# A decoder layer: projections in groups of twelve matmuls, turned keys loaded in two parts, context tiles requested earlier

**Profile.** The page is one execution under the profiler, slowest core; times in us unless marked ns, Lnnn a source line. Parts: engine busy times, 40 slices in busy tenths (PEclk is TensorE's granted clock), DMA queues, the critical chain, the costliest instruction groups (busy, mean ns, idle before and its releaser), DMA issues. The chain is left out here.

```text
span 1846.3 us, 28824 instructions
## 1 busy us (share of the span) xinstructions
PE 1448.3 (78%) x9682; PEld 1075.2 (58%) x9682; DVE 1055.3 (57%) x1863; ACT 991.3 (54%) x1952; POOL 774.7 (42%) x485
## 2 busy tenths in 40 slices
PE   3898888899856198588858879426899999999990
PEld 2677676777644044244324423316788889989990
DVE  4766575776536034134223432478688888888880
ACT  3555454555422066445635668104677777777770
POOL 2444343443430045134424500020476777767772
PEclk9998999999979599789979989555899999999996
DMA  5000000000021831850581192240799999999986
GB/s 203 1 24 12 24 12 24 12 24 18 12 89 57 143 63 47 134 140 24 99 152 58 46 137 58 95 163 15 219 291 272 277 291 293 300 274 284 293 191 120
DMA packets 132769, 230.51 MB, mean 125 GB/s; under 512 B 17657, under 2 KB 50681, under 8 KB 132160
## 3 DMA queue, kind: packets, MB, share of 16 engines
q1 hardware_dynamic: 102848, 155.70, 31.1%
q0 software_dynamic: 29248, 72.53, 18.0%
q10 hardware_dynamic: 576, 0.98, 0.2%
HBM read 164.50 MB, written 71.83 MB: 128 GB/s over the span
## 5 line engine op out<-in xcount | busy, mean ns | idle before, releaser
L934 ACT ACTIVATE stage<-xa_ring 128x1024 f32<-128x1024 f32 x256 | 246.7, 1031 | 80.0 <-PE xa_ring L1200 79.9
L911 POOL TENSOR_TENSOR xa_power<-xa_ms,xa_half 128x32 f32<-128x32 f32 x24 | 130.3, 5428 | 323.0 <-DVE xa_ms L1041 323.0
L273 POOL TENSOR_TENSOR sa_prob<-sa_prob,sa_rinv 128x1024 f32<-128x1024 f32 x64 | 121.3, 1896 | 241.2 <-DVE sa_rinv L436 241.2
L1558 POOL DMA_INDIRECT ex_xg<-xn,token x128 | 160.4, 1253 | 102.3 <-DVE ex_y L1688 54.6
L331 ACT ACTIVATE sa_prob<-sa_sc_ps,sa_nmax 128x256 f32<-128x256 f32 x256 | 118.0, 473 | 110.6 <-DVE sa_nmax L423 110.6
L72 PE MATMUL ex_ba<-ex_xh,ex_wh 128*128 128x256 f32 x512 | 150.4, 294 | 16.6 <-issue 14.3
L73 PE MATMUL ex_ba<-ex_xl,ex_wh 128*128 128x256 f32 x512 | 145.6, 284 | 0.0
L74 PE MATMUL ex_ba<-ex_xh,ex_wl 128*128 128x256 f32 x512 | 145.6, 284 | 0.0
L1212 PE MATMUL xa_out<-stage,xa_v 128*17 128x512 f32 x1024 | 138.6, 614 | 0.6 <-ACT stage L934 0.4
L1659 DVE TENSOR_TENSOR ex_wl<-ew_raw,ex_wh 128x1024 fp32r<-128x1024 f32 (+1 forms) x128 | 117.2, 957 | 37.0 <-ACT ex_wh L1602 36.4
L423 DVE TENSOR_REDUCE sa_nmax<-sa_sc_ps 128x2 f32<-128x512 f32 x128 | 82.9, 687 | 65.4 <-PE sa_sc_ps L568 65.4
(11 more groups left out here) (243 smaller groups left out, 4147.3 us busy)
## 6 DMA issues: line engine op xcount, KB each, us to landing
ew_raw<-in_L_ffn_gate_proj_dram SPq DMA_DIRECT2D x64, 384.0 KB
ew_raw<-in_L_ffn_up_proj_dram SPq DMA_DIRECT2D x64, 384.0 KB
turned<-stage SPq DMA_DIRECT2D x64, 256.0 KB, 2.8
ew_rawd<-in_L_ffn_down_proj_dram SPq DMA_DIRECT2D x64, 256.0 KB
xa_kT<-turned SPq DMA_DIRECT2D x96, 128.0 KB, 8.4
xa_qT<-turned SPq DMA_DIRECT2D x96, 128.0 KB, 10.8
ew_rawd<-in_L_ffn_down_proj_dram SPq DMA_DIRECT2D x64, 128.0 KB
sa_x<-in_x_dram SPq DMA_DIRECT2D x16, 256.0 KB, 2.7
```

Source lines behind the costliest of these rows:

```text
L273: pool.tensor_tensor(prob[:, 4 * g:4 * g + 4, :], prob[:, 4 * g:4 * g + 4, :], rinv[:, 4 * g:4 * g + 4].unsqueeze(2).to_broadcast([P, 4, 2 ...
L911: pool.tensor_tensor(power[:, i], ms[:, i], half[:], ALU.pow).then_inc(s_pw, 1)
L934: act.activation(prob[:, w % 2, 2 * i:2 * i + 2, :], ring[i][:], ACT.Exp, scale=D2 ** -0.5).then_inc(s_ex[i], 1)
L1558: pool.indirect_dma_start(out=xg[:, e % RING, j, :], out_offset=None, in_=xn3, in_offset=bass.IndirectOffsetOnAxis(token[:, at:at + 1], 0))\
```

**Starting point.**

| what | before |
|---|---|
| time, median of 3 | 1841.28 us (1836.23 to 1843.69) |
| profiled execution | 1848.08 us, its span 1846.3 us |
| busy share of the span | PE 78%, DVE 57%, ACT 54%, POOL 42% |
| idle time of PE that ended with a context tile's load | 88.0 us, 4 times |
| idle time of PE that ended with a load of queries | 14.1 us, 3 times |
| turned keys, 96 loads of 128 KB | 8.4 us from issue to landing, median |
| turned queries, 96 loads of 128 KB | 10.8 us, median |
| context tiles, 16 loads of 256 KB | 3.4 us, median |

**Computes.**

```
x = x + attn(layernorm(x), W_qkv, W_out, b_out)
x = x + xattn(layernorm(x), ctx, Wq, Wk, Wv)
x = x + ffn(layernorm(x), router, gate, up, down)

def xattn(x, context, Wq, Wk, Wv):      # 32 heads of 16
    q = heads(x @ Wq.T)
    k, v = interleaved(concat(context @ Wk.T, context @ Wv.T))
    q, k = rmsnorm(q), rmsnorm(k)
    return softmax(q @ k.T * 16 ** -0.5) @ v
```

**Patch.** Three things. `project` is called twice in a row, so that a context tile's 24 matmuls come as twelve in its first and twelve in its third step, and a query tile's twelve in its first step. The loads of `turned` are split by side: the keys of quarters 0 and 1 are requested one step after the last key tile is stored, their queries and all of quarter 2 after the last query tile, and quarter 3 at the start of the batch as before. Context tiles 0 and 1 of the next batch are requested two steps after the last context tile of the batch before was turned (step 10 of a batch), instead of four steps ahead of their own turning.

```diff
-            def load_turned(n, q):
-                sp.wait_ge(st_h, 32 * (n + 1) * KQ)
+            def load_turned(n, q, side):
+                sp.wait_ge(st_h, 32 * (n * KQ + T * (side + 1)))
                 if n > 0:
                     for i in range(2):
                         sp.wait_ge(s_sc[i], STEPS * (n - 1) + 2 * T * (q + 1))
-                for side, where in enumerate((kT, qT)):
-                    rows = turned[n % 2, side].rearrange("a (pair i d) t -> a i d pair t", i=2, d=D2)
+                rows = turned[n % 2, side].rearrange("a (pair i d) t -> a i d pair t", i=2, d=D2)
+                for r, part in enumerate(((0, 1, 0), (0, 0, 1))[side]):
                     for i in range(2):
-                        for r, part in enumerate((0, 1, 0) if side == 0 else (0, 0, 1)):
-                            at_row = i * W2 + r * D2
-                            sp.dma_start(where[at_row:at_row + D2, 4 * q:4 * q + 4, :].bitcast(F32),
-                                         rows[part, i, :, 4 * q:4 * q + 4, :]).then_inc(ld_h[q], 16)
+                        at_row = i * W2 + r * D2
+                        sp.dma_start((kT, qT)[side][at_row:at_row + D2, 4 * q:4 * q + 4, :].bitcast(F32),
+                                     rows[part, i, :, 4 * q:4 * q + 4, :]).then_inc(ld_h[q], 16)
...
             for w in WALK:
-                for n, t in at(lambda n, t: x_step(n, t) - 4, w, [(n, t) for n in range(1, B) for t in range(2)]):
+                for n, t in at(lambda n, t: x_step(n - 1, T - 1) + 2, w, [(n, t) for n in range(1, B) for t in range(2)]):
                     load_context(n, t)
...
                 for n in range(B):
+                    if w == kn_step(n, T - 1) + 1:
+                        load_turned(n, 0, 0)
+                        load_turned(n, 1, 0)
                     if w == kn_step(n, KQ - 1):
-                        for q in range(3):
-                            load_turned(n, q)
+                        for q, side in ((0, 1), (1, 1), (2, 0), (2, 1)):
+                            load_turned(n, q, side)
                     if w == STEPS * n:
-                        load_turned(n, 3)
+                        for side in range(2):
+                            load_turned(n, 3, side)
...
                 for n, j in TILES:
                     step = w - begin(n, j)
-                    if 0 <= step < (C if j < T else 2):
+                    if step in ((0, 2) if j < T else (0,)):
                         project(n, j, step)
+                        project(n, j, step + 1)
```

**Predicted.** Steps were taken as bound by PE, which stands still between batches for the one DMA queue. Gains of 30, 34, 8 and 5 us less 9 and 8 gave 60 us: 1781 us, range 1760 to 1806.

**Effect.** The kernel now needs 4.0% less time.

| | before | changed |
|---|---|---|
| median of 4 runs | 1842.49 us (1836.23 to 1844.23) | 1767.26 us (1764.18 to 1771.33) |
| ratio | | 0.9599, 95% interval 0.9566 to 0.9632 |
| profiled execution | 1848.08 us, span 1846.3 us | 1764.73 us, span 1762.9 us |

The change takes 75 us off. Of PE's waits for transfers behind the very first tile of all, the timeline of the changed kernel (start, us, engine, line, what it idled for ahead) keeps two short ones, ahead of the first scores and of the fourth batch; they answer to the earlier trace rows. The context tiles' turning, now L1149, waits for no transfer any more after that first tile.

The account below looks back on a forecast made before the run.

Parts of the forecast that it names:

- First scores 30 us earlier: Ahead of the first scores: start near 618 instead of 649 us, 30 us gained.
- The rate of 143 GB/s: Transfer rate in PE's stalls, by which 24 loads ahead take 22 us and 6 take 5.5 us.
- 22 us in each of the second and third batch, less 5 each: Context-tile stalls there go, less about 5 us each for tile 2 and turned-key stores: 34 us gained.
- the sum of 60: Whole kernel: 30 + 34 + 8 - 9 - 8 + 5 = 60 us gained.
- 8 us in the fourth batch: At the fourth batch's first scores, where PE waited 8.29 us for turned queries: 8 us gained.
- 9 us given back to stores behind key loads: Twelve key loads (11 us) go ahead of query-tile stores ScalarE waits for: 9 us lost over three batches.
- 8 us given back by the grouping: Steps without projections can't be shorter than two exponentials of 1031 ns, so alternation idles PE: 8 us lost.
- 5 us from the clock: After stalls: less time at the low clock, 5 us gained.

**Why the prediction came out right, and what was off in its sum.**

The prediction said 60 us faster (1781 us, range 1760 to 1806) than a kernel that takes 1841 us, because PE stood still between batches for context tiles queued behind 36 loads. The kernel took 1767.26 us instead of 1842.49, 75 us faster, inside the range and 14 us under the likeliest value.

**The main cause.** Three waits of PE for a context tile, 38.7, 19.9 and 19.7 us in one profile and 45.7, 21.1 and 19.6 in another, are gone. They came from the tile's place in the one queue, behind 36 loads of 128 KB. SyncE issued these in 17.2 us, but the DMA engines needed 32 us for them and the tile, at 164 GB/s, so the tile came 14.9 us after its own request, against a median of 3.4 us. That the transfers and not the issuing set the wait shows in the other profile: with 17.5 us of issuing and 135 GB/s the wait was 7 us longer. The prediction took both tiles of each batch to stand behind the loads; in the second and third batch only the second did, the first had been requested ahead of them and took 3.2 us (in the second batch). The count of waits, one in each of three batches, is the same. With nothing changed but the early requests for the first two tiles of each batch the kernel was 56 us faster; that is the main part of the gain. With nothing changed but the split of the loads, which puts 24 instead of 36 ahead of the tile, it was 37.5 us faster, and still waited 28.9, 13.4 and 14.7 us. Both together, without the grouping, gave 89 us. Earlier requests and fewer loads ahead are almost additive (56 + 37.5 = 94): with early requests alone there were still short waits, for the third context tile of each batch (tile 2, counted from 0; 6.2, 4.1 and 4.7 us) and for queries (8.1, 3.1, 1.9 and 8.1 us), and with the loads split as well only 3.2 us of waiting for queries were left, and none for these tiles.

**First scores 30 us earlier: right.** The rate of 143 GB/s that this was reckoned with came from a window that reached beyond the end of a wait; within the three long waits of that profile it was 164, 152 and 148 GB/s. In the profiled pair step 0 came 29.1 us earlier, 26.0 of it in the cross attention, the rest because that execution began the cross attention 3.1 us earlier. Against the other profile of the kernel before, with its longer first wait, it is 33.0 us.

**22 us in each of the second and third batch, less 5 each: the deduction failed.** The steps in which PE had waited for the context tile, 32 to 33 and 64 to 65, shrank by 22.7 and 23.3 us. The 5 us to be given back, for context tile 2 and for stores of turned keys behind the last quarter's loads, did not appear: behind 24 loads PE did not wait for tile 2. Behind 36 it did, with the early requests alone, for 4.1 and 4.7 us. So these two batches gave 46 us and not 34. The other errors, below, nearly cancel this in the profiled pair: 26.0 us ahead of the first scores, 46.0 here and 5.1 in the fourth batch, less 12.7 in steps with projections of context tiles, are 64 of the 65 us saved in the cross attention. That the sum of 60 comes so near 65 is in part luck of errors with different signs; the other profile of the kernel before, with its longer first wait, makes it 75 to 78 us, and the measured 75 lie in that range.

**8 us in the fourth batch: too much.** The wait for queries went from 8.3 to 3.2 us, 5 us (2.0 us were left in the second profile of the changed kernel).

**9 us given back to stores behind key loads: right in kind, half in size, and in one batch only.** Ahead of the first scores ScalarE waited 7.9 us for a store behind the twelve key loads, and the last turned tile of that batch came 4.6 us later from the cross attention's start than before (89.8 instead of 85.2 us). In the batches with scores nothing was lost there: with the split of the loads as the only change, steps 16 to 32 and 40 to 64 took 51.1 and 97.9 us, and the 53.8 and 101.5 us before are no less than these and the waits of 2.65 and 3.16 us for queries in them.

**8 us given back by the grouping: right in cause, too small.** Going back to six matmuls a step took 15 us off the changed kernel's median and 11 to 14 us off its cross attention; alone the grouping made the kernel before 10 us slower by the medians (ratio 1.0051, 1.002 to 1.0083), 6 to 9 us in steps 0 to 127. PE does the same 406 us of work over the steps, in 455 us without and 468 us with grouping. The prediction took two exponentials of 1.03 us as the least length of a step without projections; in the pair looked at it was 2.35 us, as ScalarE has two shorter instructions of the projections to do between them. A long step does not give that back: the pair took 6.88 us instead of about 6.45. Waits for exponentials are 6 of the 13 us, idle time ahead of projections without a named releaser 4 more; where the latter comes from was not found out. So one of the change's three parts works against the other two.

**5 us from the clock: right in kind, about 3 us seen.** The granted clock in the stalls was 0.50, and the first matmuls behind them still ran at that level. After the wait of 19.87 us in the kernel before, the six projection matmuls took 2.80 us; the next six, at a granted clock of 1.00, took 1.55:

```profile
786.25 1.12 PE L1146 MATMUL xa_b<-ident,stage 128*128 128x128 f32 x4 [19.87 <-DMA stage<-in_ctx_dram]
787.02 0.78 PE L72 MATMUL xa_pr<-xa_wh,xa_xh 128*128 128x512 f32 x1
...
789.82 0.74 PE L1200 MATMUL xa_ring<-xa_qT,xa_kT 64*128 64x512 f32 x4
...
792.01 0.47 PE L72 MATMUL xa_pr<-xa_wh,xa_xh 128*128 128x512 f32 x1
...
793.56 0.73 PE L1200 MATMUL xa_ring<-xa_qT,xa_kT 64*128 64x512 f32 x4
```

The turning ahead of them took 0.77 us up to the first of these matmuls, elsewhere 0.38 (717.37 to 717.75 us). Together that is about 1.6 us a wait, 3 us in two batches (an estimate from these rows). It lies within the 22.7 and 23.3 us: they exceed the waits of 19.87 and 19.73 us by 2.8 and 3.5 us. The changed kernel even paid some clock elsewhere: in its first four steps, behind a wait of 2.86 us for queries, the granted clock was 0.81, against 1.00 in the kernel before and in the one without grouping. The Trainium skill, "TensorE: Matmul & The Clock Gate", Part 1, has the clock at one of two levels, 1.2 or 2.4 GHz; the trace agrees in so far as the stretches above are at 0.50 and 1.00, and in the changed kernel the scores behind the wait of 2.86 us take 1.22 us for four matmuls and 0.73 us later on.

**What stays open.** Over the whole program the profiled pair differs by 83 us, the medians by 75. The part ahead of the cross attention, which the change does not touch either, ended anywhere from 511.2 to 522.5 us in the eight profiles, 3 us apart in this pair. 15 us of the pair lie among the experts, which the change does not touch; seven of eight profiled executions, the kernel before among them, have the stretch from the last step on at 674.7 to 676.3 us and only one at 691.6. It is no property of the kernel before; why one execution lost it stays open, and so does why the first lump of loads ran at 164 GB/s in one profile and at 135 in another.

**What to carry to other kernels.**

Where all transfers leave from one in-order queue, look at the place of a small urgent load before looking at bandwidth: 256 KB that was needed at once stood behind 4.7 MB of which two thirds were needed 8 to 16 steps later, and asking for it while its buffer was long free was worth more (56 us) than the one splitting of the bulk that was tried (37.5 us). Spread matrix work evenly over the steps when another engine sets each step's least length: bunched, it turns the other engine's slack into idle time of PE. And when a change has several parts, time each alone; here the fastest kernel that was run leaves one of the three out.

**What the runs showed of the hardware.**

- A load of 128 KB cost SyncE about 0.47 us to issue (2.77 to 2.86 us for six), but the loads of the first lump landed one every 0.82 us in one profile and every 1.01 us in the other. 36 of them and the context tile behind took SyncE 17 us and the DMA engines 32 and 39 us, and PE's wait followed the second: 38.7 and 45.7 us.
- These loads of 16 rows ran at 135 to 164 GB/s with the DMA engines busy 96% and more, while the experts' stretch of the kernel before moved 285 GB/s from 1400 to 1700 us, at a busy share of 1.04.
- The same program's first wait was 38.7 us in one execution and 45.7 in another, and one stretch with nothing changed took 691.6 us once and 674.7 to 676.3 us in the seven other profiles. A difference of 10 us between two single profiles of this kernel means little until the stretch is named in which it lies.
